# A selective scan over images instead of scan directions: rows repeated through memory, and a written list of side steps for each engine

### What does this kernel compute?

```python
x = x + _L0_conv_ref(_gn(x), ...)          # x is (4, 16, 16, 192)
t = _to_tokens(x)                          # (4, 256, 192)
t = t + _L1_attn_ref(_ln_t(t), ...)        # performer attention, 12 heads of 16, 64 features
t = t + _L1_ffn_ref(_ln_t(t), ...)         # softmax attention on 6 of 12 heads that a router picks
# _L0_conv_ref: in-projection, 3x3 depthwise convolution, silu, then for 4 directions k
dts = jax.nn.softplus(dts + dt_projs_b[None, :, :, None])
def step(h, inp):                          # h has 96 channels x 16 states per image and direction
    u_t, d_t, B_t, C_t = inp
    dA = jnp.exp(d_t[..., None] * As)
    h = h * dA + (d_t * u_t)[..., None] * B_t[:, :, None, :]
    y = jnp.einsum('bkcn,bkn->bkc', h, C_t)
    return (h, y)
y = out_y[:, 0] + inv_y[:, 0] + wh_y + invwh_y     # directions 2 and 3 run backwards
# then layer norm, gate by silu(z), out-projection
# _L1_ffn_ref: logits of the mean token, top_k(logits, 6), one-hot mask, q, k, v, softmax, Wo, layer norm
```

### What was edited?

- A pass of 12 units is now one image with two ways (a direction and its transposed order) in the row, and the backward directions scan with reversed rows. A unit holds 16 channels x 8 states. There are still 8 passes, 96 units of 128x512.
- The bf16 parts and the spreading matmuls go. The step and the input are written to a DRAM buffer once a pass, and a DMA of 128 partitions x 4 KB repeats 16 rows 8 times each for every unit, into four buffers. ScalarE and VectorE read them in SBUF. B comes from a matmul into two PSUM banks once a pass; C goes through DRAM.
- The exponential of a unit is two instructions of 255 columns. The sum of the states is done in three matmuls with 32 output rows each, on three row blocks of `y_acc`, for three units at a time, without a split by direction: an image is added up twice (`add_y`) and its steps can start after its own two passes.
- From VectorE to others: the eviction of q and k features (now a relu on ScalarE and an addition on GpSimd), the normalization of `tn` and `un` (ScalarE), the epsilon (GpSimd), step times input (GpSimd). The router computes rank and gain in columns on 96 partitions, without the matmul `cr`.
- Each engine has its own list of side steps behind each unit, and PSUM banks are assigned by a string. The last entry (96) of a list is what follows the last unit. The group norm and convolution ahead of the first unit cover image 0 alone.

```diff
-HALVES = 2
-IMG = IMAGES // HALVES
-TOK = IMG * L
-TILES = TOK // P
+IMG = 2
+WAYS = 2
+TOK = WAYS * L
+TILES = IMG * L // P
 CK = CH // 2
 DI, NS, RANK, DIRS = 96, 16, 12, 4
-GRP = P // NS
-UNITS = DI // GRP
-CHUNK = 32
-CHUNKS = DI // CHUNK
-PER_CHUNK = CHUNK // GRP
+SN = 8
+GRP = P // SN
+GROUPS = DI // GRP
+PARTS = NS // SN
+UNITS = PARTS * GROUPS
+PER_IMAGE = DIRS // WAYS
...
-RING = 3
-SLOTS = 3
+RING = 4
+SLOTS = 6
+IN_SLOTS = 4
+DECAY_SLOTS = 2
 STATE_SLOTS = 4
-Y_LAG = 3
+CHUNK = 32
+CHUNKS = DI // CHUNK
+PER_CHUNK = CHUNK // GRP
+BATCH = CHUNKS
+Y_LAG = 4
...
+PE_SIDE = {
...
+    58: "fv.0 s0.0 cx.1", 61: "at.1 t0.0 aT.1 d.7 p.1", 64: "s1.0", 67: "hT.1 b0.6 lg.1 b1.6",
...
+    96: "yT.3 cx.2 gT.3 o.3 at.2 fo.0 aT.2 tT.3 p.2 q0.3 q1.3 q2.3 kv00.3 kv01.3 kv10.3 kv11.3 hT.2 fo.1 lg.2 cx.3 at.3 aT.3 p.3 wqk.2 wv.2 fq.2 hT.3 fk.2 lg.3 fv.2 s0.2 wqk.3 t0.2 s1.2 wv.3 fq.3 fk.3 t1.2 fv.3 s0.3 w.2 t0.3 s1.3 fo.2 t1.3 w.3 fo.3"}
...
+            def keep_step(n):
+
+                sp.wait_ge(S["step"], n + 1)
                 if n >= 2:
-                    sp.wait_ge(S[gone], UNITS * (n - 1))
-                for c in range(GRP):
-                    sp.dma_start(dst[c * NS:(c + 1) * NS, n % 2, :], bc[at:at + NS, :]).then_inc(S[there], 16)
-
-            for n in range(SCANS):
-                taken(sp, f"d{n}")
-                repeat(n, DI, b_rep, "drive", "b_there")
-                if n > 0:
-                    repeat(n, DI + NS, c_rep, "outp", "c_there")
-
-                if n >= 2:
-                    sp.wait_ge(S["bc_inp"], UNITS * (n - 1))
-                for j in range(CHUNKS):
-                    for part, (src, s) in enumerate(((hi, "hi"), (mid, "mid"), (lo, "lo"))):
-                        sp.wait_ge(S[s], 2 * (n + 1))
-                        sp.dma_start(stack[CHUNK * part:CHUNK * (part + 1), n % 2, j, :],
-                                     src[CHUNK * j:CHUNK * (j + 1), :, :]).then_inc(S["stack"][j], 16)
-                    if n == 0 and j == 0:
-                        repeat(n, DI + NS, c_rep, "outp", "c_there")
+                    sp.wait_ge(S["decay"], UNITS * (n - 1))
+                sp.dma_start(step_rows[n % 2], step2[0:DI, :, :].rearrange("p a t -> p (a t)")).then_inc(S["step_kept"], 16)
+
+            def repeat_step(u):
+
+                _, _, _, g = unit(u)
+                n = u // UNITS
+                if u % UNITS == 0:
+                    sp.wait_ge(S["step_kept"], 16 * (n + 1))
+                if u >= IN_SLOTS:
+                    sp.wait_ge(S["decay"], u - IN_SLOTS + 1)
+                    sp.wait_ge(S["drive"], u - IN_SLOTS + 1)
+                rows = step_rows[n % 2, GRP * g:GRP * (g + 1), :]
+                sp.dma_start(in_rep[:, u % IN_SLOTS, :, :].rearrange("p a t -> p (a t)"),
+                             rows.unsqueeze(1).to_broadcast([GRP, SN, 2 * TOK])).then_inc(S["in_there"][u % IN_SLOTS], 16)
...
+            def pre_inp(n):
+
+                pool.wait_ge(S["sp_max"], n + 1)
+                pool.wait_ge(S["xs"], n // PER_IMAGE + 1)
+                g.tensor_tensor(step2[0:DI, 1, :], step2[0:DI, 0, :], xs[:, n // PER_IMAGE, :, :].rearrange("p e l -> p (e l)"),
+                                ALU.mult).then_inc(S["step"], 1)
...
+                if step[0] == "q":
+                    i = 2 * int(step[1])
+                    taken(pool, f"{step}_{n}")
+                    g.tensor_scalar(qp[:, i:i + 2, b * L:(b + 1) * L], qp[:, i:i + 2, b * L:(b + 1) * L], KERNEL_EPS, None, ALU.add).then_inc(S["query"], 1)
+                if step[:2] == "kv":
+                    t, j, w = 2 * b + int(step[2]), int(step[3]), HPC * FEAT
+                    taken(pool, f"{step}_{n}")
+                    g.tensor_scalar(kp[:, t, j * w:(j + 1) * w], kp[:, t, j * w:(j + 1) * w], KERNEL_EPS, None, ALU.add).then_inc(S["key"], 1)
...
+                _, back, part, c16 = unit(u)
+                slot = u % IN_SLOTS
+                act.wait_ge(S["in_there"][slot], 16 * (u // IN_SLOTS + 1))
+                if u >= DECAY_SLOTS:
+                    act.wait_ge(S["state"], u - DECAY_SLOTS + 1)
+                kept = slice(0, L - 1) if back else slice(1, L)
+                for e in range(WAYS):
+                    at = (part * DIRS + WAYS * back + e) * GROUPS + c16
+                    ins = a.activation(decay[:, back, u % DECAY_SLOTS, e, kept],
+                                       in_rep[:, slot, 0, :].rearrange("p (e l) -> p e l", e=WAYS)[:, e, kept],
+                                       ACT.Exp, scale=a_neg[:, at:at + 1])
+                ins.then_inc(S["decay"], 1)
...
+                    a.activation(qp[:, i:i + 2, b * L:(b + 1) * L], bank(name)[:, :].rearrange("p (i l) -> p i l", i=2),
+                                 ACT.Relu).then_inc(freed(name), 1)
...
+                _, _, part, c16 = unit(u)
+                slot = u % IN_SLOTS
+                if u % GROUPS == 0:
+                    dve.wait_ge(S["b_there"], PARTS * (u // UNITS) + part + 1)
+                dve.wait_ge(S["in_there"][slot], 16 * (u // IN_SLOTS + 1))
+                if u:
+                    dve.wait_ge(S["state"], u)
+                v.tensor_tensor(drv[:, :], in_rep[:, slot, 1, :], b_bc[part][:, :], ALU.mult).then_inc(S["drive"], 1)
 
             def scan(u):
 
...
                 dve.wait_ge(S["decay"], u + 1)
                 if u >= STATE_SLOTS:
                     dve.wait_ge(S["outp"], u - STATE_SLOTS + 1)
-                v.tensor_tensor_scan(state[:, u % STATE_SLOTS, :], decay[:, u % SLOTS, :, :].rearrange("p b l -> p (b l)"),
-                                     inp_bc[u % 2][:, :], 0.0, ALU.mult, ALU.add).then_inc(S["state"], 1)
+                back = unit(u)[1]
+                order = slice(None, None, -1) if back else slice(None)
+                held = decay[:, back, u % DECAY_SLOTS, :, :].rearrange("p e l -> p (e l)")
+                v.tensor_tensor_scan(state[:, u % STATE_SLOTS, :][:, order], held[:, order], drv[:, :][:, order],
+                                     0.0, ALU.mult, ALU.add).then_inc(S["state"], 1)
...
             def add_y(n):
 
-                h, k = n // DIRS, n % DIRS
-                dve.wait_ge(S["y_mm"], UNITS * (n + 1))
-                rows = y_sum[:].rearrange("p (b l) -> p b l", b=IMG)
-                turned = y_sum[:].rearrange("p (b y x) -> p b x y", b=IMG, x=SIDE)
...
-                elif k == 2:
-                    v.tensor_tensor(rows, rows, y_acc[0:DI, :].rearrange("p (b l) -> p b l", b=IMG)[:, :, ::-1],
-                                    ALU.add).then_inc(S["y_ev"], 1)
-                else:
-                    for b in range(IMG):
-                        src = y_acc[0:DI, b * L:(b + 1) * L].rearrange("p (x y) -> p x y", x=SIDE)
-                        if k == 3:
-                            src = src[:, ::-1, ::-1]
-                        v.tensor_tensor(turned[:, b, :, :], turned[:, b, :, :], src, ALU.add).then_inc(S["y_ev" if b else "y_part"], 1)
-
-            def statistics(n, i, src_of, tag, eps):
+                if n >= IMG:
+                    fetched(dve, f"yT_{n - IMG}")
+                v.scalar_tensor_tensor(y_sum[:, b, :], xs[:, n, 0, :], dsum[:, 0:1], y_acc[0:DI, 0:L],
+                                       ALU.mult, ALU.add).then_inc(S["y_part"], 1)
+                dve.wait_ge(S["y_part"], n + 1)
+                turned = y_sum[:, b, :].rearrange("p (y x) -> p x y", x=SIDE)
+                v.tensor_tensor(turned, turned, y_acc[0:DI, L:2 * L].rearrange("p (x y) -> p x y", x=SIDE),
+                                ALU.add).then_inc(S["y_ev"], 1)
...
-            def normed(n, i, dst, src_of, tag):
-
-                b = n % IMG
-                dve.wait_ge(S["rsqrt_" + tag], n + 1)
-                for t in range(2):
-                    v.tensor_scalar(dst[:, 2 * b + t, :], src_of(t), mv[:, i, 2 * b + t, 0:1], rs[:, i, 2 * b + t:2 * b + t + 1],
-                                    ALU.subtract, ALU.mult).then_inc(S["norm_" + tag], 1)
...
-                lj = lg_.unsqueeze(1).to_broadcast([1, HEADS, HEADS])
...
-                v.tensor_tensor(gt[:], tri[:], val_[:, 2, :].unsqueeze(1).to_broadcast([1, HEADS, HEADS]), ALU.mult).then_inc(S["slot_of"], 1)
-                v.tensor_tensor(msum_, val_[:, 2, :], lg_, ALU.add).then_inc(S["slot_of"], 1)
-                dve.wait_ge(S["slot_of"], 2 * (n + 1))
-                v.reduce_sum(val_[:, 0, :], gt[:], AX_X).then_inc(S["vals"], 1)
-                v.tensor_tensor(val_[:, 1, :], msum_, lg_, ALU.subtract).then_inc(S["vals"], 1)
-                dve.wait_ge(S["vals"], 2 * (n + 1))
-                v.tensor_copy(valr[:, b, :, :], val_.rearrange("p a b -> p (a b)").unsqueeze(2).to_broadcast([1, 3 * HEADS, HD])).then_inc(S["val_rows"], 1)
+                v.reduce_sum(lcol[:], own[:], AX_X).then_inc(S["logit_col"], 1)
+                dve.wait_ge(S["logits"], n + 1)
+                dve.wait_ge(S["logit_col"], n + 1)
+                for c in range(2):
```

(173 more changed lines are left out.)

909 lines of the change are left out of this document (373 added, 536 removed), and 27 rows, old and new, of tables (ACT_SIDE, DVE_SIDE, PE_SIDE, POOL_SIDE).

### Where does the old version spend its time?

One profiled execution on the slowest core, in us unless ns is written; L12 is line 12 of the kernel. 1 busy time (PEld: TensorE's weight loads), 2 busy tenths in 40 slices (PEclk: granted clock), 3 DMA queues, 4 the chain that ended last, 5 costly groups with the idle time before them and its releaser, 6 DMA issues. The chain is left out here.

```text
span 461.3 us, 5553 instructions
## 1 busy us (share of the span) xinstructions
PE 371.3 (80%) x1669; PEld 214.3 (46%) x1669; DVE 346.4 (75%) x622; ACT 179.8 (39%) x405; POOL 206.9 (45%) x210
## 2 busy tenths in 40 slices
PE   5825499697887867857999998896989999969691
PEld 4612133142332312323557555553865786958450
DVE  5885989878999999999789898987457356263514
ACT  2565354554563534423243332335225211135340
POOL 7131697867895967774653863451121010000001
PEclk9999889979897987785999999999799989588966
DMA  5502212011121110110101010000000000000000
GB/s 121 106 21 64 56 26 64 23 41 34 23 58 34 47 40 18 40 43 9 47 21 33 11 34 1 0 2 1 2 17 1 1 0 17 2 1 1 1 17 18
DMA packets 15743, 12.69 MB, mean 28 GB/s; under 512 B 7279, under 2 KB 11361, under 8 KB 15713
## 3 DMA queue, kind: packets, MB, share of 16 engines
q1 hardware_dynamic: 15713, 12.33, 11.7%
HBM read 2.62 MB, written 0.79 MB: 7 GB/s over the span
## 5 line engine op out<-in xcount | busy, mean ns | idle before, releaser
L559 POOL TENSOR_TENSOR outp<-state,c_rep 128x512 f32<-128x512 f32 x96 | 126.4, 1321 | 93.0 <-PE y_acc L1397 43.1
L1019 DVE TENSOR_TENSOR_SCAN state<-decay,inp_bc 128x512 f32<-128x512 f32 x96 | 117.2, 1221 | 9.3 <-DVE inp_bc L1010 4.3
L1397 PE MATMUL y_acc<-outp,band 128*96 128x512 f32 x192 | 111.2, 666 | 6.7 <-DVE y_sum L1034 2.6
L732 ACT ACTIVATE decay<-step_bc,a_neg 128x510 f32<-128x510 f32 x96 | 64.9, 683 | 47.0 <-PE step_bc L1384 46.8
L1010 DVE TENSOR_TENSOR inp_bc<-b_rep,inp_bc 128x512 f32<-128x512 f32 x96 | 65.5, 682 | 7.1 <-PE inp_bc L1388 6.9
L1388 PE MATMUL inp_bc<-room_s,spread 96*128 96x512 bf16 x96 | 41.0, 427 | 31.1 <-DVE state L1019 31.0
L494 POOL TENSOR_TENSOR rs<-mv,neg_half 128x2 f32<-128x2 f32 x16 | 11.1, 696 | 120.0 <-DVE mv L1055 119.9
L1384 PE MATMUL step_bc<-room_s,spread 96*128 96x512 bf16 x96 | 39.9, 415 | 12.7 <-DMA room_s<-lo 11.6
L1397 PEld LDWEIGHTS y_acc<-outp,band 128*96 128x96 f32 x192 | 34.3, 182 | 24.7 <-issue 10.3
L1388 PEld LDWEIGHTS inp_bc<-room_s,spread 96*128 96x128 bf16 x96 | 9.9, 103 | 65.9 <-DVE state L1019 56.8
L1384 PEld LDWEIGHTS step_bc<-room_s,spread 96*128 96x128 bf16 x96 | 10.4, 109 | 32.5 <-issue 27.3
(11 more groups left out here) (346 smaller groups left out, 650.8 us busy)
## 6 DMA issues: line engine op xcount, KB each, us to landing
b_rep<-bc SPq DMA_DIRECT2D x64, 32.0 KB, 1.9
c_rep<-bc SPq DMA_DIRECT2D x64, 32.0 KB, 2.0
room_s<-hi SPq DMA_DIRECT2D x24, 64.0 KB, 2.0
room_s<-mid SPq DMA_DIRECT2D x24, 64.0 KB, 2.0
room_s<-lo SPq DMA_DIRECT2D x24, 64.0 KB, 2.0
x_tok<-in_x_dram SPq DMA_DIRECT2D x2, 384.0 KB, 3.8
out_dram<-room_g SPq DMA_DIRECT2D x4, 192.0 KB, 2.0
room_a<-in_L_attn_w_qkv_dram SPq DMA_DIRECT2D x1, 432.0 KB, 6.5
```

Of the source, the lines that this page charges most:

```text
L559: g.tensor_tensor(outp[:, u % SLOTS, :], state[:, u % STATE_SLOTS, :], c_rep[:, n % 2, :], ALU.mult).then_inc(S["outp"], 1)
L732: a.activation(decay[:, u % SLOTS, :, 1:L], step_bc[u % 2][:, :].rearrange("p (b l) -> p b l", b=IMG)[:, :, 1:L], ACT.Exp, scale=a_neg[:, ...
L1019: v.tensor_tensor_scan(state[:, u % STATE_SLOTS, :], decay[:, u % SLOTS, :, :].rearrange("p b l -> p (b l)"), inp_bc[u % 2][:, :], 0.0, AL ...
L1397: t_.matmul(y_acc[0:DI, :], band[:, at:at + DI], outp[:, u % SLOTS, :], start=(g12 == 0), stop=(g12 == UNITS - 1)).then_inc(S["y_mm"], 1)
```

### How long did it take before?

| what | before |
|---|---|
| median time of 3 runs (lowest to highest) | 461.15 us (460.66 to 462.93) |
| the profiled execution: its time, its span | 463.01 us, 461.3 us |
| busy: PE, PE weight load | 371.3 us (80%), 214.3 us (46%) |
| busy: DVE, ACT, POOL | 346.4 us (75%), 179.8 us (39%), 206.9 us (45%) |
| mean granted TensorE clock | 0.891 |
| first scan begins, last scan begins | 41.0 us, 309.8 us |
| HBM read, written | 2.62 MB, 0.79 MB |

### What was predicted before the run?

VectorE was to bound the scan units, with DMA narrowly hidden, and TensorE's work the stretch behind them. 38 us of start + 255 us of units + 112 us behind = 405 us, plus 6 us of waits: 411 us, between 394 and 436 us.

### Did it help?

The kernel now needs 9.4% less time.

The changed kernel takes 418.87 us (median of 4 runs, 415.75 to 419.19), the kernel before 460.95 us beside it. The ratio is 0.906, 95% interval 0.901 to 0.911. The forecast was 411 us, between 394 and 436 us. The profiled execution took 419.19 us, its span is 417.5 us.

What follows compares the result with a forecast made beforehand.

Steps and rivals of the forecast that it cites:

- 38 us of start: Ahead of the first scan unit: one image handled instead of two, but a round trip through DRAM, 38 us.
- 255 us of scan units: In the scan units: VectorE stays near 240 us busy, 255 us with its waits from product to scan and back.
- 112 us behind them: Behind the units: image 3 whole and image 2 from its context on are left, 112 us at 83% TensorE density.
- 6 us for steps that wait in fixed lists: Added to the sum of 405 us: 6 us more for steps waiting in fixed lists, making 411 us.
- three quarters: Behind the units: TensorE's work left is roughly three quarters of 124 us, 92 us.
- hidden, narrowly: In the units: a unit needs 2.3 us of DMA against 2.65 us of VectorE, so DMA is hidden.
- The rate of 228 GB/s: Repeating DMA in the units: the old queue's rate at full use, 228 GB/s, taken for fetching 512 KB a unit.
- the feared 150 GB/s with 486 us: Strongest slower case: repeating DMA reaches only 150 GB/s, units 336 us, total 486 us; slower by over 0.5% had 0.06.
- stops being a limit: In the units: TensorE, busy for 226.3 of 270 us before, no longer spreads rows and no longer limits.
- cancel against the moved steps: In the units: work taken off VectorE and side steps added there cancel; VectorE stays near 240 us.

### Why the forecast of 411 us held, and which of its steps missed

The measured 418.9 us lies in the range of 394 to 436 us, and the sign and the place of the gain were right. The forecast added 38 us of start, 255 us of scan units, 112 us behind them and 6 us for steps that wait in fixed lists. The profiled execution has 48.0, 262.0 and 107.5 us. The start and the units were put 17 us too low together, the stretch behind the units 4.5 us too high, and the 6 us, for which no row was named, covered half of what remained. That the total is only 8 us off is in part luck.

- **The cause.** The main cause of the 42 us is where the side steps stand: steps of images 0, 1 and 2 that followed the last scan unit now run beside the units, and the stretch behind the units fell from 150 to 107.5 us. The changed kernel with about the old kernel's steps behind the units took 461.0 us (ratio to the old kernel 0.9995, 0.9961 to 1.0028), with the DMA, the lighter VectorE and the columns of the router all kept. The prediction had named this stretch as the gain. Image 2's part follows from the order of the passes, image by image: its last sum is done at 250 us, in the old kernel at 315 us, behind the units. With its eleven early steps put back the kernel took 440.7 us (434.0 to 442.3), and 443.7 us with other PSUM banks, so 15 to 25 us of the gain are theirs. The rest is image 0's and image 1's. Image 0's sum is done earlier too (112 us for 175), image 1's is not (174 us), and no run separates what the order and what the lighter engines did for them.
- **Behind the units: 112 us forecast, 107.5 us measured.** The share of TensorE's work left was forecast at three quarters (92 us, which at the density of 83% make 111 us, not 112); measured are 85.9 us of 124.3 us, 69%, at a clock of 0.74 for 0.85. The density is 80%. The number of matmuls fell further, from 822 to 498. The fall of the clock wasn't in the sum. What such a fall can cost shows in two executions that have the same 550 matmuls behind the units in different PSUM banks: 128.3 us at 0.78 and 137.3 us at 0.71, with nearly the same idle time of TensorE (31.9 and 31.7 us).
- **The units: 255 us forecast, 262 us measured.** This term was mis-sized in both parts: VectorE is busy for 232 us, not 240 us, and idle for 30 us, not 15 us. DMA was called "hidden, narrowly", and that was a little too kind. It is busy all of the first 120 us of units, and halving the repeated bytes (the input rows left out) brought the kernel from 418.9 to 411.0 us, with 4.6 us in the units. That is a small part of the 30 us: with half of the bytes VectorE still idles for 25 us, in many short waits that no run took apart. The rate of 228 GB/s that the sum took from the old queue measured 244 GB/s, so the feared 150 GB/s with 486 us did not come.
- **TensorE "stops being a limit": right for the total.** With the sums of states in matmuls of 96 rows instead of three overlapping blocks of 32, the matmul time of the sums rose from 46.5 to 103.9 us and the kernel took 419.6 us, no different, though the units were 5.6 us longer in its profile. The clock rose from 0.75 to 0.89 in the units. The Trainium skill, TensorE: Matmul & The Clock Gate, section "What's actually happening", has two levels, 1.2 and 2.4 GHz, of which activity releases the upper. In the units the trace agrees, with means between the two levels: TensorE was busy for 223.8 of 267.6 us at 0.89 and for 205.9 of 262.0 us at 0.75.
- **The start: 38 us forecast, 48 us measured** (45.9 to 48.4 us in the variants that have the same start). This is the largest miss. The step that failed is that one image instead of two ahead of the first unit makes the start shorter, so that a round trip through DRAM fits in. The rows of the step are ready at 36.8 us, 2.5 us later than in the old kernel, and the in-projections of images 1 to 3 stand ahead of image 0's step projection on TensorE (24.0 to 29.4 us); another order was not run. From there to the first exponential it takes 8.6 us, for 5.5 us in the old kernel: 3.0 us for the write to DRAM and its notice, then the first repeat of 512 KB with a second in flight beside it (5.0 us where ScalarE stood idle until it was there), and side steps of image 1 that ScalarE had still to do. Side steps of the next pass on VectorE make it 1.4 us more to the first scan. The prediction named the round trip and gave it too little, and it did not count the side steps ahead of the first unit.
- **The lighter VectorE.** The forecast let it cancel against the moved steps, and roughly so it did: with the old division of steps the units take 250.8 us for the old 270 us, 19 us less, and the moved steps bring them back to 262 us. In that old division the 19 us are given back, 5 us at the start and 11.6 us behind the units. That run's order and banks behind the units were untuned and its clock there lower (0.79 for 0.85), so up to these 11.6 us could be a gain that it hides. Beside the moved steps the lighter VectorE is needed: with the evictions of q and k features back on it, 9 us of work beside the units, the ratio went from 0.906 to 0.923, some 8 us.

What stays open: how much of the stretch behind the units in the changed kernel is due to the clock, since no run held it still; what image by image passes alone bring to images 0 and 1; and what the router in columns brings by itself, as its steps weren't tried alone.

### What carries over to other kernels?

When a loop that fills one engine is followed by a stretch that fills another, ask first which later steps could stand beside the loop, and what order of the outer loop makes their inputs ready early: here the stretch behind the loop fell by 43 us, and summing one image at a time had image 2 ready 65 us earlier, while the lighter instructions in the old division of steps brought nothing to the total. To find what a large rewrite owes to each part, move only the steps back and keep the rest. A new transfer through DRAM must be priced twice, by its rate in the steady state and by its latency where nothing is yet there to hide it. And what waits in an engine's list ahead of the first unit of a loop counts as start, whatever image it belongs to.

### What did the runs show of the hardware?

- Overlapped matmuls of 32 output rows on three row blocks took 46.5 us where the same 192 instructions with 96 rows took 103.9 us, 2.2 times less, though one of them lasts longer (815 ns for 686 ns, at clocks of 0.75 and 0.89). The Trainium skill, TensorE: Matmul & The Clock Gate, section "Measured speedup vs the span model", gives 2.38 times for three column tiles; the 2.2 here come near it, though the clocks of the two runs differ.
- In the scan units less work for TensorE went with a lower clock: busy for 205.9 of 262.0 us at 0.75, with the sums of 96 rows for 223.8 of 267.6 us at 0.89, in the old kernel for 226.3 of 270 us at 0.90. So of 57 us taken off the sums TensorE's busy time kept only 18 us. Busy time alone doesn't tell the clock: ahead of the first unit it was 0.93 with TensorE busy for 33.4 of 48.0 us, and 1.00 in the old kernel with 20.7 of 41.0 us.
- A DMA of 4 KB rows from DRAM, repeated 8 times each, moved 243 GB/s at a busy share of 1.00 over 120 us. With 2 KB rows the share was 0.42 at 138 GB/s.
- GpSimd's addition in place of 128x512 took 1497 ns and of 128x384 1196 ns, where VectorE's eviction with addition and maximum had taken 688 and 553 ns. Moving 17 us of VectorE's work cost GpSimd 37 us, beside some 14 us of ScalarE for the relu. It paid: with the evictions back on VectorE the kernel was some 8 us slower, and GpSimd is busy for only 178.8 of the units' 262.0 us.
